# Small operations of a hyperbolic attention front moved to GpSimd, with a minimum as the exponential's bias and no loop

## The chip, the cores and the metric

One core of one Trainium2 chip. The metric is the device time of one execution in microseconds; it is the median of several runs. The engines are TensorE (PE, with its weight loads as PEld), VectorE (DVE), ScalarE (ACT), GpSimd (POOL) and the DMA queue of SyncE (SP). Each has its own program, and they meet at semaphores.

## What is computed

The kernel runs a small network of ten stages over 16 sequences of 256 tokens with 128 features. The change touches only the first stage, an attention with 16 heads of 8 features whose score mixes a Euclidean and a hyperbolic part. Cut to what matters:

```
q, k, v = heads(x @ Wqkv.T + bqkv)
alpha = sigmoid(x @ Walpha.T);  spike = sigmoid(x @ Wimp.T) > threshold
qn = q / max(norm(q), 1e-12) * sigmoid(qk_scale) * 1.5        # the same for k
q_hyp = expmap0(qn)     # sinh(n)*u/n, then time = sqrt(1 + sum(space*space))
inner = -q_hyp[0]*k_hyp[0] + q_hyp[1:] @ k_hyp[1:]
dist = arccosh(max(-inner, 1 + 1e-6))
scores = (1 - alpha) * (q @ k.T)/sqrt(8) - alpha * dist**2 / curv_k
attn = softmax(where(causal, scores, -inf)) * spike
y = (attn @ v) @ Wout.T + bout
```

## The kernel before

All activations stay in SBUF in the tensor X (128 partitions, 32 tiles of 128 tokens and a pad). `hyperbolic_attention_stage` handles one sequence in one call of `body(b, par)`. A body has eight units, u = 0 to 7. A unit is one tile of 128 queries against four heads, and keys cover 128 tokens for u below 4 and 256 for u from 4 on, so that its arrays are 512 or 1024 wide.

A unit passes through the engines with lags. In iteration u:

- PE computes the inner product of unit u into SI. DVE (`excess`, L1830 and L1833) turns it into an argument in `ww`.
- ACT (`root`, L1609 and L1611) takes a root as log and exponential. GpSimd (`argument`, L1423) adds `dd` to it.
- ACT (`distance`, L1620 and four L1627) finishes the distance of unit u-2.
- DVE (`scores`, four L1843) takes Euclidean score less distance of unit u-3, with a running maximum in `top`; L1848 negates the maximum into `negtop`. ACT (`exponentials`, four L1638) uses `negtop` as bias.
- PE transposes the probabilities of unit u-5 (L1481), DVE (L1870) and ACT (L1599) copy them out of PSUM, and PE multiplies them with v (L1525).

Between these parts stand jobs, which all use one PSUM bank M and so go one after another: "x" (transpose the normalised input), "f" (the projection, which DVE adds a bias to and writes into F), "s" (transpose the operands of a sequence, read by ACT at L1564 and DVE at L1710), "u", "w" and "o" (the output). `Jobs` fixes at which unit each runs, and for which sequence.

The front prepares the operands of the sequence two ahead. `front_operands(j, par, piece)` has six pieces, all in DVE's program. Piece 0 (norms) comes after unit 3, pieces 1 to 4 after units 4 to 7, and piece 5 after unit 0 of the next body. They are about 40 small instructions, mostly 64 elements wide, where nearly each waits for the one before on the semaphore `front`. ACT takes part twice: `inverse_roots` (L1577, L1579) after unit 4 waits for piece 1, and after unit 7 for piece 4. The units and pieces lie in program order, so an engine that waits in a piece also holds back its next unit.

`over_sequences` writes out bodies 0 and 15 and an epilogue, and puts the bodies 1 to 14 in a hardware loop of seven turns with two bodies each. In that loop semaphore values are computed with register instructions. Finished operands go through DRAM (`bounce`, on SP) and come back as stacks for PE.

Of the kernel before, what the change touches and what calls it, by code (L numbers as in the profile page):

```python
# [1232 lines left out]
def hyperbolic_attention_stage(nc, g, w, name):  # L1233
# [8 lines left out]
    with ExitStack() as ctx:  # L1242
# [23 lines left out]
        top, negtop = sb("top", [P, PRING, HC]), sb("negtop", [P, PRING, HC])  # L1266
# [7 lines left out]
        sig_ready, front, logs_ready, roots_ready, hi_ready, parts_ready = (sem(n) for n in (  # L1274
            "sigmoid_exp_ready", "front_steps", "root_logs_ready", "roots_ready", "hi_ready", "parts_ready"))
# [4 lines left out]
        e_ready, top_ready, neg_ready, exp_done = (sem(n) for n in ("e_ready", "top_ready", "neg_ready", "exp_done"))  # L1280
# [48 lines left out]
        STEPS_N, STEPS_A, STEPS_SA, STEPS_R, STEPS_Z, STEPS_S = 2, 9, 14, 16, 16 + 5 + 4, 16 + 5 + NSERIES + 1 + 6  # L1329
        STEPS = STEPS_S + 5  # L1330

        with nc.Block() as block:
            @block.sync
            def _(sp):
# [30 lines left out]
                bounce(0, True, counts(0, 0))  # L1365
                bounce(1, True, counts(1, 1))
                bounce(0, False, counts(2, 0))
                with sp.Fori(0, (NB - 2) // 2) as i:
                    odd, even = counts(i * 2 + 3, 1), counts(i * 2 + 4, 0)
                    bounce(1, False, odd)  # L1370
                    bounce(0, False, even)

                sp.wait_ge(parts_out, 32 * (NB + 1))
                for i in range(2):
                    sp.wait_ge(st_in[i], 16 * NIN * (NB // 2 + 1 - i))

            @block.gpsimd
            def _(pool):
# [32 lines left out]
                for i in range(2):  # L1411
                    c = Chain(pool, zeroed, 5 + 2 * i)
                    c(nc.gpsimd.memset(vp[i][:, :, :, :], 0.0))
                    c(nc.gpsimd.memset(vp[i][:, :, :, 8:9], 1.0))

# [8 lines left out]

                for k in range(2):
                    split_parts(0, 0, k)
                moments_pool(pool, g, st, 1, LATER)
                moments_done(pool, st, 1)

                def body(b, par):  # L1430
                    for u in range(UN):
                        last = isinstance(b, int) and b == NB
                        if u == 0 and not last:
                            x_normalise(b + 2, par)
                        argument(b, u)
                        if u in (1, 2) and not last:
                            split_parts(b + 1, par ^ 1, u - 1)

                over_sequences(pool, body, body)

            @block.tensor
            def _(pe):
                pe = Engine(pe)
                pe.wait_ge(w_in, 16 * len(loads))

# [39 lines left out]
                def products(out, par, kind, v, nk, mask):  # L1485
                    t, c = v // NC, v % NC
                    out = out[:, 0:HC * nk].rearrange("p (h k) -> p h k", h=HC)
                    for i in range(HC // 2):
# [3 lines left out]
                        if mask:  # L1492
                            ins = nc.tensor.matmul(o2[:, :, t * P:(t + 1) * P], g.identb[:, :], g.maskb[:, :, :],
# [11 lines left out]
                def euclid(b, u, par):  # L1505
# [3 lines left out]
                    pe.wait_ge(top_ready, n)  # L1509
# [32 lines left out]
                over_sequences(pe, body, body)  # L1542

            @block.scalar
            def _(act):
# [23 lines left out]
                def sigmoid_exp(j, par):  # L1569
                    act.wait_ge(front, j * STEPS + STEPS_N)  # L1570
# [11 lines left out]
                def v_copy(j, par):  # L1582
                    act.wait_ge(front, j * STEPS + STEPS_N)
# [46 lines left out]
                def exponentials(b, u):  # L1630
# [44 lines left out]
                over_sequences(act, body, body)  # L1675

            @block.vector
            def _(dve):
# [22 lines left out]
                def read(kind, k, j, par, n):  # L1701
                    if kind == "f":
                        dve.wait_ge(m_ready, n + 1)
                        dve.wait_ge(v_ready, j - 1)
                        v_.tensor_tensor(F[par][:, k, :], M[:, 0:NCOL], ball[:, :], ALU.add).then_inc(m_read, 1)
# [11 lines left out]

# [13 lines left out]
                def front_operands(j, par, piece):  # L1731
# [3 lines left out]
                    space = squares[1]  # L1735
                    first = sq[:, :, :].rearrange("p t (k d) -> p (t k) d", d=8)[:, :, 0]
                    c = Chain(dve, front, j * STEPS + (0, STEPS_N, STEPS_A, STEPS_R, STEPS_Z, STEPS_S)[piece])

                    def refine(i):

# [769 lines left out]
```

## Time and profile before

| | us |
|---|---|
| median of 3 runs | 4035.05 (4028.68 to 4040.04) |
| the profiled execution | 4043.77 |
| its span | 4042.1 |
| busy: PE, DVE, ACT, GpSimd | 2938.5, 2632.9, 1961.9, 1451.2 |

The profile's first part says that DVE is busy 65% of the whole span. Its second part cuts the span into 40 slices; in the first eleven DVE shows 6 to 8 tenths, and they are the stage that is changed. A timeline row gives start, duration, engine, line, operation, output and inputs, and how often it came in a row; in brackets stands the idle time before it, and who ended it. A row of stretches gives the stretch, its length, and for PE, PEld, DVE, ACT and GpSimd the busy time and the count, then the granted clock of TensorE, the share of the DMA engines and GB/s. A row of waits reads: who waited for whom, total us, times, longest.

### The profile page before, as it was taken

Reading aid. Unit: us, or ns where it says so; the run is one execution under the profiler, and the core shown is the slowest. Engines: PE = TensorE matmul, PEld = TensorE weight load, DVE = VectorE, ACT = ScalarE, POOL = GpSimd, SP = SyncE. Lnnn points to the kernel's source line nnn. Section 1 sums busy time; section 2 is a strip of 40 time slices with the busy share of each in tenths; the row PEclk is TensorE's granted clock in tenths of the full one; section 3 lists DMA queues with packets and bytes.
Section 4 is the critical chain, followed back from the end, with each engine's and each line's share of the span. In section 5 each row is a group of like instructions: output and inputs, shape, how many; then the busy total and the mean of one; then the engine's idle time right before and its main releaser. Section 6 shows DMA issues by size and latency. Waiting matters only on the chain. (4 is left out here: it accounts for less than half of the span.)

```text
span 4042.1 us, 73416 instructions
## 1 busy us (share of the span) xinstructions
PE 2938.5 (73%) x21810; PEld 1755.8 (43%) x21810; DVE 2632.9 (65%) x6297; ACT 1961.9 (49%) x4461; POOL 1451.2 (36%) x1648
## 2 busy tenths in 40 slices
PE   2555555555558869949968868969999995569955
PEld 1233333323224436524433436637777673434434
DVE  6888888888846736645536755666666664546644
ACT  2777777777726641025525652015454542335533
POOL 4332332333243420042234322045555555632145
PEclk9565656666669979969978988979999997879978
DMA  2221212122134410034424420010000000044300
GB/s 58 39 48 24 47 24 47 32 39 40 32 56 71 68 26 1 0 61 72 64 40 67 71 45 1 1 37 1 0 0 0 0 0 12 4 72 71 53 13 21
DMA packets 230934, 137.39 MB, mean 34 GB/s; under 512 B 24112, under 2 KB 227440, under 8 KB 230384
## 3 DMA queue, kind: packets, MB, share of 16 engines
q1 hardware_dynamic: 230640, 134.00, 19.0%
q8 instruction: 119, 1.95, 0.2%
q14 instruction: 175, 1.43, 0.2%
HBM read 91.71 MB, written 40.63 MB: 33 GB/s over the span
## 5 line engine op out<-in xcount | busy, mean ns | idle before, releaser
L740 DVE TENSOR_REDUCE s_negmax<-s_S 128x4 f32<-128x1024 f32 (+1 forms) x512 | 552.9, 1089 | 299.9 <-PE s_S L618 149.9
L674 ACT ACTIVATE s_probsT<-s_S 128x1024 f32<-128x1024 f32 (+1 forms) x512 | 466.7, 918 | 395.6 <-PE s_S L638 210.9
L1423 POOL TENSOR_TENSOR s_ww<-s_ww,s_dd 128x512 f32<-128x512 f32 (+1 forms) x128 | 233.8, 1827 | 691.2 <-ACT s_ww L1611 691.2
L218 POOL TENSOR_TENSOR rstd<-rstd,neghalf 128x36 f32<-128x36 f32 (+3 forms) x24 | 109.7, 4573 | 586.6 <-DVE rstd L200 407.7
L1086 ACT ACTIVATE s_probs<-s_S,s_negmax 128x256 f32<-128x256 f32 (+1 forms) x512 | 209.5, 434 | 147.2 <-DVE s_negmax L1187 147.2
L943 POOL TENSOR_TENSOR s_probs<-s_probs,s_rinv 128x512 f32<-128x512 f32 (+1 forms) x128 | 188.5, 1473 | 249.7 <-DVE s_rinv L1197 247.0
L2012 PE MATMUL s_Y<-s_w,s_hid 128*128 128x512 f32 x512 | 235.0, 602 | 0.0
L500 POOL CAST s_mparts<-s_negmax 128x32 bf16<-128x32 f32 x64 | 13.5, 211 | 615.5 <-DVE s_negmax L740 494.7
L1481 PE MATMUL s_PT<-ident,s_probs 128*128 128x128 f32 x768 | 165.3, 376 | 87.2 <-DVE s_probsT L1870 87.2
L632 PE MATMUL s_S<-s_qst,s_kst 51*128 51x256 bf16 (+1 forms) x2048 | 190.2, 266 | 50.3 <-DMA s_qst<-s_mT 35.8
L1490 PE MATMUL s_SI<-s_kst,s_qst 96*128 96x256 bf16 (+1 forms) x256 | 92.5, 459 | 177.5 <-DVE s_dd L1830 158.3
L1638 ACT ACTIVATE s_probs<-s_probs,s_negtop 128x256 f32<-128x256 f32 (+1 forms) x512 | 189.6, 441 | 56.6 <-DVE s_negtop L1848 56.1
L1187 DVE TENSOR_REDUCE s_negmax<-s_S 128x4 f32<-128x512 f32 (+1 forms) x128 | 122.5, 957 | 132.6 <-PE s_S L1029 129.5
L611 PE MATMUL s_S<-s_kst,s_qst 48*128 48x256 bf16 (+1 forms) x2048 | 196.0, 274 | 9.0 <-DVE s_negmax L740 6.0
L1627 ACT ACTIVATE s_ww<-s_ww,s_SA 128x256 f32<-128x256 f32 (+1 forms) x512 | 191.0, 443 | 17.4 <-ACT s_ww L1620 4.4
L550 PE MATMUL s_MA<-s_probsT,s_vp 128*32 128x256 f32 (+1 forms) x3072 | 191.5, 368 | 2.4 <-issue 1.9
L1481 PEld LDWEIGHTS s_PT<-ident,s_probs 128*128 128x128 f32 x768 | 130.9, 197 | 142.8 <-issue 126.1
L2141 DVE SCALAR_TENSOR_TENSOR s_acc<-s_Y,s_weight,s_acc 128x128 f32<-128x128 f32 x448 | 133.2, 345 | 89.1 <-PE s_Y L2012 86.5
L2054 ACT ACTIVATE s_gate<-s_GA 128x1024 f32<-128x1024 f32 x32 | 32.8, 1025 | 308.7 <-PE s_GA L1998 292.0
L2253 PE MATMUL s_ZT<-ident,s_zs 128*128 128x128 f32 x256 | 62.9, 333 | 137.0 <-POOL s_zs L2231 128.7
L1830 DVE TENSOR_SCALAR s_dd<-s_SI 128x512 f32<-128x512 f32 (+1 forms) x128 | 122.3, 956 | 45.9 <-issue 19.1
L1843 DVE CUSTOM_DVE_ANT_0 s_probs<-s_SE,s_ww 128x256 f32<-128x256 f32 (+1 forms) x512 | 151.0, 350 | 0.0
(329 smaller groups left out, 7726.7 us busy)
## 6 DMA issues: line engine op xcount, KB each, us to landing
scratch<-s_parts SPq DMA_DIRECT2D x98, 384.0 KB, 2.6
s_kst<-scratch SPq DMA_DIRECT2D x1176, 32.0 KB
s_qst<-scratch SPq DMA_DIRECT2D x768, 32.0 KB
s_qst<-scratch SPq DMA_DIRECT2D x204, 64.0 KB
X<-x SPq DMA_DIRECT2D x4, 512.0 KB, 6.3
s_qst<-s_mT SPq DMA_DIRECT2D x128, 12.0 KB
s_w<-moe_w SPq DMA_DIRECT2D x2, 1024.0 KB, 5.2
out<-X SPq DMA_DIRECT2D x4, 512.0 KB, 4.9
```

What stands on the lines that cost most here:

```text
L550: ins = nc.tensor.matmul(M[32 * h:32 * h + 32, q0:T], vp[j % 2][:, kt, HC * k + h, :], probsT[:, p % PRING, h % 2, kt * T:(kt + 1) * T - q ...
L611: ins = nc.tensor.matmul(out[:, hh, i * T:i * T + nk], qst[buf][r, 2 * c4 + i, t * P:(t + 1) * P], kst[buf][r, 2 * c4 + i, 0:nk], start=i ...
L632: ins = nc.tensor.matmul(out[:, hh, kt * T:(kt + 1) * T - q0], kst[buf][r, c, kt * P:(kt + 1) * P], qst[buf][r, c, q0:T], start=kt == 0, s ...
L674: nc.scalar.activation(probsT[:, p % PRING, :, 0:n], scores_view("e", p)[:, :, 0:n], ACT.Exp).then_inc(exp_done, 1)
L740: v_.tensor_reduce(out=negmax[:, j % 2, t, :, 2 * c4:2 * c4 + 2], in_=view, axis=AX, op=ALU.max, negate=True).then_inc(max_ready, 1)
L943: nc.gpsimd.tensor_tensor(pr, pr, rinv[:, r, :].unsqueeze(2).broadcast_to([P, HC, nk]), ALU.mult).then_inc(norm_done, 1)
L1086: ins = nc.scalar.activation(probs[:, r, h, 0:keys(u) * P], v[:, h // 2, h % 2, :], ACT.Exp, bias=negmax[:, r, h:h + 1], accum_out=rowsum[ ...
L1423: nc.gpsimd.tensor_tensor(x, x, dd[:, u % DRING, 0:nk], ALU.add).then_inc(arg_ready, 1)
L1481: ins = nc.tensor.transpose(PT[kt][:, h * P:(h + 1) * P], probs[:, v % PRING, h, kt * P:(kt + 1) * P], g.ident[:, :])
L1627: ins = nc.scalar.activation(y, y, ACT.Square, scale=sa)
L1638: ins = nc.scalar.activation(y, y, ACT.Exp, bias=negtop[:, r, h:h + 1])
L2012: ins = nc.tensor.matmul(Y[half][:, :], hid[:, par, HK + kk, t * P:(t + 1) * P], w2[:, kk, half * 4 * P:(half + 1) * 4 * P], start=kk == 0 ...
```

## The change

1. Pieces 1 to 5 of the front move from DVE's program into GpSimd's, at the same places of a body: after `argument` of units 4 to 7, and ahead of `x_normalise` in unit 0. Piece 0 stays on DVE as `norms`. The two steps on the sigmoid and the spike comparison stay there too, as `gates` after unit 4. Where DVE's form did two operations on two tensors in one instruction, GpSimd has two instructions.
2. `scores` computes distance less score with a running minimum in `low`. The exponential takes scale -1 and `low` as its bias, so that L1848 and the semaphore `neg_ready` go. A mask with the opposite sign, `maskp`, is made by GpSimd at the start, and PE waits for it before its first instruction (`zeroed`, 11).
3. The loop goes: `every_sequence` writes out all 17 bodies on every engine. SP issues one bounce less.

```diff
+def every_sequence(body):
+    for b in range(NB + 1):
+        body(b, b % 2)
...
+                c = Chain(pool, zeroed, 9)
+                c(nc.gpsimd.memset(maskp[:, :, :], 0.0))
+                c(nc.gpsimd.affine_select(out=maskp[:, :, :], in_=maskp[:, :, :], compare_op=ALU.is_ge, fill=-MASKED,
+                                          base=0, pattern=[[0, 2], [-1, P]], channel_multiplier=1))
+
+                def front_operands(j, par, piece):
...
+                    def refine(i):
+
+                        x, y_, a = squares[i][:, :, :], roots[i][:, :, :], work[i][:, :, :]
+                        pool.wait_ge(roots_ready, 2 * j + i + 1)
+                        c(nc.gpsimd.tensor_tensor(a, y_, y_, ALU.mult))
+                        c(nc.gpsimd.tensor_tensor(a, a, x, ALU.mult))
+                        c(nc.gpsimd.tensor_scalar(a, a, -0.5, 1.5, ALU.mult, ALU.add))
+                        c(nc.gpsimd.tensor_tensor(y_, y_, a, ALU.mult))
+
+                    if piece == 1:
+                        pool.wait_ge(norms_ready, 5 * j + 5)
...
+                        for k in range(NSERIES - 1, NSERIES - 4, -1):
+                            c(nc.gpsimd.tensor_scalar(fl(gz), fl(gz), C[k], None, ALU.add))
+                            c(nc.gpsimd.tensor_tensor(fl(gz), fl(gz), fl(z), ALU.mult))
...
+                pool.wait_ge(setup, 10)
+                for piece in range(1, 6):
+                    front_operands(0, 0, piece)
                 for k in range(2):
                     split_parts(0, 0, k)
+                for piece in range(1, 5):
+                    front_operands(1, 1, piece)
                 moments_pool(pool, g, st, 1, LATER)
                 moments_done(pool, st, 1)
...
                         if u == 0 and not last:
+                            front_operands(b + 1, par ^ 1, 5)
                             x_normalise(b + 2, par)
                         argument(b, u)
                         if u in (1, 2) and not last:
                             split_parts(b + 1, par ^ 1, u - 1)
-
-                over_sequences(pool, body, body)
+                        if u in (4, 5, 6, 7) and not last:
+                            front_operands(b + 2, par, u - 3)
+
+                every_sequence(body)
...
                 pe.wait_ge(w_in, 16 * len(loads))
+                pe.wait_ge(zeroed, 11)
...
-                    act.wait_ge(neg_ready, n + 1)
+                    act.wait_ge(low_ready, n + 1)
                     for h in range(HC):
                         y = probs[:, r, h, 0:nk]
-                        ins = nc.scalar.activation(y, y, ACT.Exp, bias=negtop[:, r, h:h + 1])
+                        ins = nc.scalar.activation(y, y, ACT.Exp, scale=-1.0, bias=low[:, r, h:h + 1])
...
-                                out=probs[:, r, h, 0:nk], in0=SE[:, part], in1=x[:, part], scale=1.0, scalar=MASKED,
-                                op0=ALU.subtract, op1=ALU.max, accum_out=top[:, r, h:h + 1])
-                        ins.then_inc(top_ready, 1)
-                        dve.wait_ge(top_ready, en + 1)
-                        v_.tensor_scalar(negtop[:, r, :], top[:, r, :], -1.0, None, ALU.mult).then_inc(neg_ready, 1)
+                                out=probs[:, r, h, 0:nk], in0=x[:, part], in1=SE[:, part], scale=1.0, scalar=-MASKED,
+                                op0=ALU.add, op1=ALU.min, accum_out=low[:, r, h:h + 1])
+                        ins.then_inc(low_ready, 1)
...
-                        if u == 0 and not last:
-                            front_operands(b + 1, par ^ 1, 5)
-                        if u in (3, 4, 5, 6, 7) and not last:
-                            front_operands(b + 2, par, u - 3)
-
-                over_sequences(dve, body, body)
+                        if u == 3 and not last:
+                            norms(b + 2, par)
+                        if u == 4 and not last:
+                            gates(b + 2)
+
+                every_sequence(body)
```

PE at the start of the stage. `s_xs` is the normalised input, `s0_zeroed` the semaphore that GpSimd raises as it clears buffers. Before:

```order
L1451 MATMUL s_M<-ident,s_xs 128x128 [waits s0_xs_ready,s0_weights_in]
L1451 MATMUL s_M<-ident,s_xs 128x128
L1453 MATMUL s_M<-s_wall,s_xnT 128x401 [waits s0_job_read] x2
L1460 MATMUL s_M<-ident,s_ops 128x128 [waits s0_front_steps,s0_job_read]
L1461 MATMUL s_M<-ident,s_F 128x128
```

After:

```order
L1545 MATMUL s_M<-ident,s_xs 128x128 [waits s0_xs_ready,s0_zeroed,s0_weights_in]
L1545 MATMUL s_M<-ident,s_xs 128x128
L1547 MATMUL s_M<-s_wall,s_xnT 128x401 [waits s0_job_read] x2
L1554 MATMUL s_M<-ident,s_ops 128x128 [waits s0_front_steps,s0_job_read]
L1555 MATMUL s_M<-ident,s_F 128x128
```

The first transpose has one more wait, and all of PE's program stands behind it.

DVE at the end of the last body, after the scores of its unit 7. Before (`s_gz` and the rows to `s_ops` are piece 4, `s_probsT` is the next unit's copy):

```order
L1729 TENSOR_TENSOR X<-X,s_M 128x128
L1797 SCALAR_TENSOR_TENSOR s_gz<-s_gz,s_z 128x64 x2
L1799 TENSOR_SCALAR s_gz<-s_gz 128x64
L1801 TENSOR_TENSOR s_rn<-s_rn,s_gz 128x64
L1802 TENSOR_TENSOR s_gz<-s_gz 128x64
L1803 TENSOR_TENSOR s_squares<-s_squares,s_gz 128x64
L1804 TENSOR_SCALAR s_squares<-s_squares 128x64
L1806 TENSOR_SCALAR s_rn<-s_rn 128x2x16
L1808 TENSOR_TENSOR s_ops<-s_F,s_rn 128x256 x2
L1870 COPY s_probsT<-s_PT 128x512
```

After:

```order
L1867 ISA s_probs,s_low<-s_ww,s_SE 128x256
L1867 ISA s_low 128x1
L1822 TENSOR_TENSOR X<-X,s_bo 128x128
L1824 TENSOR_TENSOR X<-X,s_M 128x128
L1892 COPY s_probsT<-s_PT 128x512
```

Ten instructions between the output's addition and the next copy have left DVE.

GpSimd from unit 7 of one body to unit 1 of the next. Before, in the loop (`s_ww` is the argument, L51 are register instructions):

```order
L1423 TENSOR_TENSOR s_ww<-s_ww,s_dd 128x1024
L1393 ISA
L1393 TENSOR_TENSOR s_xc<-X,mean 128x256
L51 REGISTER_ALU
L1395 REGISTER_ALU
L1395 TENSOR_TENSOR s_xs<-s_xc,rstd 128x256
L51 ISA
L1423 TENSOR_TENSOR s_ww<-s_ww,s_dd 128x512
```

After (piece 4 down to the row with `s_F`, piece 5 from the row after it to `x2x32`):

```order
L1508 TENSOR_TENSOR s_ww<-s_ww,s_dd 128x1024 [waits s0_root_ready,s0_front_steps]
L1476 TENSOR_SCALAR s_gz<-s_gz 128x64
L1477 TENSOR_TENSOR s_gz<-s_gz,s_z 128x64 [waits s0_front_steps]
...
L1487 TENSOR_TENSOR s_ops<-s_F,s_rn 128x256 [waits s0_front_steps]
L1487 TENSOR_TENSOR s_ops<-s_F,s_rn 128x256
L1433 TENSOR_TENSOR s_root_work<-s_roots 128x64 [waits s0_roots_ready,s0_front_steps]
...
L1496 TENSOR_TENSOR s_ops<-s_squares,s_roots 128x2x32 [waits s0_front_steps]
L1394 TENSOR_TENSOR s_xc<-X,mean 128x256 [waits s0_xs_ready,s0_front_steps]
L1396 TENSOR_TENSOR s_xs<-s_xc,rstd 128x256 [waits s0_centred]
L1508 TENSOR_TENSOR s_ww<-s_ww,s_dd 128x512 [waits s0_root_ready] x2
```

Seventeen small instructions now stand between the argument of unit 7 and that of unit 0, with a wait for ACT's roots among them.

## Rows read from the trace of the kernel before

**Rows 1.** Stretches: the stage, two bodies in the loop, the body written out.

```profile
0.00:1125.00 1125.00, 595.15 (x3540) 331.83 (x3540) 937.62 (x2585) 790.77 (x1699) 355.21 (x258) 0.65 0.20 39
193.36:323.90 130.54, 72.22 (x440) 40.51 (x440) 111.49 (x304) 97.98 (x210) 40.20 (x28) 0.63 0.20 37
1040.86:1101.98 61.12, 33.65 (x216) 19.02 (x216) 54.91 (x153) 48.94 (x106) 18.81 (x12) 0.64 0.19 39
```

**Rows 2.** Waits of ACT in the body written out, 1040.86 to 1102 us.

```profile
ACT s_roots L1577 <- DVE s_ops L1808: 7.5, 2, 4.2
ACT s_ww L1609 <- DVE s_ww L1833: 3.8, 2, 2.4
ACT s_roots L1577 <- DVE s_squares L1772: 2.6, 1, 2.6
ACT s_probs L1638 <- DVE s_negtop L1848: 1.7, 2, 1.4
```

**Rows 3.** Timeline of ACT: first work after a turn, and roots around the written-out body.

```profile
652.91 1.15 ACT L1620 ACTIVATE s_ww<-s_ww,s_one 128x1024 f32<-128x1024 f32 x1 [3.41 <-issue]
...
1040.86 0.26 ACT L1577 ACTIVATE s_roots<-s_squares 128x64 f32<-128x64 f32 x1 [4.17 <-DVE s_ops L1808]
...
1101.98 0.26 ACT L1577 ACTIVATE s_roots<-s_squares 128x64 f32<-128x64 f32 x1 [3.31 <-DVE s_ops L1808]
```

**Rows 4.** Forms and durations of DVE's line 1848.

```profile
L1848 DVE TENSOR_SCALAR s_negtop<-s_top x128: 170/170/2280, 94.2 to 1112.5; 128x4 f32<-128x4 f32 x128
```

**Rows 5.** Timeline of GpSimd in the second stage: small and 256-wide operations in a chain.

```profile
1184.09 0.21 POOL L500 CAST s_mparts<-s_negmax 128x32 bf16<-128x32 f32 x1 [4.77 <-DVE s_negmax L740]
1184.38 0.24 POOL L501 TENSOR_TENSOR s_mres<-s_negmax,s_mparts 128x32 f32<-128x32 f32 x1
...
1191.15 0.61 POOL L466 TENSOR_TENSOR s_xc<-X,mean 128x256 f32<-128x256 f32 x1
1191.85 0.61 POOL L468 TENSOR_TENSOR s_xs<-s_xc,rstd 128x256 f32<-128x256 f32 x1
```

**Rows 6.** Groups by line and form: the wide argument on GpSimd.

```profile
L1423 POOL TENSOR_TENSOR s_ww<-s_ww,s_dd 128x1024 f32<-128x1024 f32 x64 | 151.8, 2372 | 384.4 <-ACT s_ww L1611 384.4
```

**Rows 7.** Timeline of ACT in units 6 and 7 of the body written out.

```profile
1087.90 1.28 ACT L1638 ACTIVATE s_probs<-s_probs,s_negtop 128x128 f32<-128x128 f32 x4 [0.26 <-DVE s_negtop L1848]
...
1089.55 1.14 ACT L1620 ACTIVATE s_ww<-s_ww,s_one 128x1024 f32<-128x1024 f32 x1
1090.72 1.71 ACT L1627 ACTIVATE s_ww<-s_ww,s_SA 128x256 f32<-128x256 f32 x4
1094.78 1.06 ACT L1609 ACTIVATE s_ww<-s_ww 128x1024 f32<-128x1024 f32 x1 [2.36 <-DVE s_ww L1833]
```

**Rows 8.** Timeline of the head of the stage, several engines.

```profile
2.42 0.42 POOL L144 TENSOR_SCALAR_AFFINE_SELECT maskb<-maskb 128x256 bf16<-128x256 bf16 x1
...
15.41 0.69 PE L1451 MATMUL s_M<-ident,s_xs 128*128 128x128 f32 x2 [15.41 <-DMA s_curv<-l0a_log_k]
...
32.72 0.15 POOL L1414 MEMSET s_vp<- 128x32 f32 x1
...
42.35 0.27 DVE L1817 TENSOR_TENSOR s_ops<-s_squares,s_roots 128x64 f32<-128x64 f32 x1
...
47.87 0.69 PE L1451 MATMUL s_M<-ident,s_xs 128*128 128x128 f32 x2 [1.41 <-DVE s_resid L1710]
...
53.14 0.58 DVE L1705 TENSOR_TENSOR s_F<-s_M,s_ball 128x401 f32<-128x401 f32 x1 [1.80 <-PE s_M L1453]
...
56.42 0.19 DVE L1762 TENSOR_TENSOR s_sal<-s_sg,s_curv 128x32 f32<-128x32 f32 x1
...
75.37 5.45 POOL L218 TENSOR_TENSOR rstd<-rstd,neghalf 128x32 f32<-128x32 f32 x1 [25.20 <-DVE rstd L204]
...
82.40 0.66 PE L1451 MATMUL s_M<-ident,s_xs 128*128 128x128 f32 x2 [9.46 <-POOL s_xs L1395]
```

**Rows 9.** Timeline of DVE: one operation of piece 4 that nothing disturbs.

```profile
1100.22 0.23 DVE L1802 TENSOR_TENSOR s_gz<-s_gz 128x64 f32<-128x64 f32 x1
```

More of the change, by code:

```diff
@@ L1363, in bounce @@
                                              ).then_inc(st_in[par], 16)
[L1365 to L1373, printed above, removed]
+                for j in range(NB):
+                    bounce(j % 2, j < 2, counts(j, j % 2))
+                sp.wait_ge(parts_out, 32 * NB)
                 for i in range(2):
-                    sp.wait_ge(st_in[i], 16 * NIN * (NB // 2 + 1 - i))
+                    sp.wait_ge(st_in[i], 16 * NIN * (NB // 2))
             @block.gpsimd
@@ L1582, in v_copy @@
                 def v_copy(j, par):
-                    act.wait_ge(front, j * STEPS + STEPS_N)
+                    act.wait_ge(norms_ready, 5 * j + 2)
                     if isinstance(j, int) and j < 2:
@@ L1673, in body @@
                             v_copy(b + 1, par ^ 1)
-                over_sequences(act, body, body)
+                every_sequence(body)
             @block.vector
@@ L1729, in read, with gates @@
                         v_.tensor_tensor(dst, dst, M[:, 0:P].unsqueeze(1), ALU.add).then_inc(m_read, 1)
-                def front_operands(j, par, piece):
+                def gates(j):
+                    c = Chain(dve, norms_ready, 5 * j + 2)
+                    dve.wait_ge(sig_ready, j + 1)
+                    c(v_.tensor_scalar(sg[:, :, :], sg[:, :, :], 1.0, None, ALU.add))
+                    c(v_.reciprocal(sg[:, :, :], sg[:, :, :]))
+                    c(v_.tensor_scalar(SPK[:, bass.ds(j * TT, TT)], sg[:, :, H], thr[:, 0:1], None, ALU.is_gt))
@@ L1733, in front_operands, with norms @@
+                def norms(j, par):
                     f = F[par]
                     fl = lambda x: x[:, :, :].rearrange("p t k -> p (t k)")
[L1735 to L1739, printed above, removed]
-                        x, y_, a = squares[i][:, :, :], roots[i][:, :, :], work[i][:, :, :]
-                        dve.wait_ge(roots_ready, 2 * j + i + 1)
-                        c(v_.tensor_tensor(a, y_, y_, ALU.mult))
-                        c(v_.tensor_tensor(a, a, x, ALU.mult))
-                        c(v_.tensor_scalar(a, a, -0.5, 1.5, ALU.mult, ALU.add))
-                        c(v_.tensor_tensor(y_, y_, a, ALU.mult))
@@ L1819, in front_operands @@
-                    if isinstance(j, int):
-                        assert c.n == j * STEPS + done, (c.n, done)
+                    c = Chain(dve, norms_ready, 5 * j)
+                    dve.wait_ge(m_read, after_front(j, "f", 1))
+                    dve.wait_ge(front, (j - 1) * STEPS + STEPS_S)
+                    qk = f[:, :, 0:2 * P]
+                    c(v_.tensor_tensor(sq[:, :, :], qk, qk, ALU.mult))
+                    c(v_.tensor_reduce(out=fl(n2), in_=sq[:, :, :].rearrange("p t (k d) -> p (t k) d", d=8),
+                                       axis=AX, op=ALU.add))
@@ L1874, in _ @@
                     if (kind, k) == ("f", 1):
-                        for piece in range(6 - j):
-                            front_operands(j, j, piece)
+                        norms(j, j)
+                        gates(j)
                 halves_vector(dve, g, st, g.X, LATER)
```

137 lines of the change are left out of this document (65 added, 72 removed).

## The prediction

> **What bounds the kernel now.** I read the page first, to see where the changed stage lies: it is the first 1125 of 4042.1 us [rows 1], and only there does the change act. Inside it I compared stretches. A pair of bodies in the hardware loop takes 130.54 us, so 65.27 for a sequence; the last body, written out without a loop, does the same work in 61.12 [rows 1]. DVE is busy 54.91 us of that one, ACT 48.94, GpSimd 18.81, PE 33.65. DVE looks like the bound, but I price the change by the waits of ACT: ACT does something in every unit, and each of its waits ends on DVE. In the written-out body it waits 7.5 us for piece 4 of the front (4.2 of them belong to the body before, so 3.3), 2.6 for piece 1, 3.8 for the second line of `excess` and 1.7 for `negtop` [rows 2]. That is 11.4; the other 49.7 of the 61.12 us are ACT's own work with its small gaps. A body can't be shorter than that while ACT's work stays as it is, and it stays.
>
> So the question for a body is which waits ACT has afterwards. The sum has three terms: the loop, the head of the stage, the waits.
>
> **The loop.** Writing out bodies 1 to 14 makes them like the last body: 14 x (65.27 - 61.12) = 58 us less. What goes is the stop at the turn, 3.41 us on ACT [rows 3] in every second body, and some 2.5 us a body of register instructions between waits. Bodies 15 and 16 already follow one another without a turn, so the gain is measured, not hoped for. More instructions are fetched in a straight line; the rows around the last body show no stop for that (1101.98 waits for DVE) [rows 3], so I add nothing.
>
> **The head.** PE now waits for `maskp`, and GpSimd makes that after it has cleared the stacks and `vp`. Its last clearing ends at 32.87 us; a memset and a select of 256 columns follow, at most 0.42 each [rows 8]. So PE's first transpose moves from 15.41 to 33.7 us. From there I follow the chain with the steps of sequence 1, which are undisturbed: transpose to the second write of F is 5.85 us (47.87 to 53.72), from there to the end of the gates 2.7 (to 56.42) [rows 8], which makes 42.3. Pieces 1 to 5 on GpSimd cost 15.4 (below), ACT's four short root operations between them 1.3, which makes 59.0. Before, piece 5 ended at 42.62, and the gates of sequence 1 were done 13.8 us after [rows 8]: 72.8 now. Behind these stand pieces 1 to 4 of sequence 1 with one pair of roots (14.3), the power of 5.45 us, piece 5 (1.75) and `x_normalise` (1.3): 95.6. PE began that transpose at 82.40 before [rows 8]. The head costs **13 us**. DVE's statistics, which ran in that time, are ready earlier than the power can start.
>
> **The pieces on GpSimd.** The trace has no operation of 64 columns on GpSimd, and no `tensor_scalar` at all. In a chain, where each waits for the one before, an operation of 32 columns takes 0.29 us from start to start, with one input as with two (0.21 and 0.24 busy), and one of 256 columns 0.70 (0.61 busy) [rows 5]. These are the bounds for 64 columns. I take 0.35, since 64 is far nearer to 32: 0.29 plus 32/224 of the difference. Then piece 1 (6 instructions) is 2.0 us, piece 2 (7) 2.7, piece 3 (12) 4.2, piece 4 (12, two of them 256 wide) 4.7, piece 5 (5) 1.75: 15.4 us a sequence. GpSimd's busy time goes from 19 to 32 us a body, far from full. Its order matters, not its sum.
>
> The port adds to this. `negtop`, 4 columns, takes 0.17 us and up to 2.28 when it begins beside GpSimd's argument [rows 4]: it is held until the other is done. The same can hit a piece on GpSimd while DVE runs its second `excess` line. I charge 0.5 or 0.6 us for each of pieces 1, 3 and 4. The Trainium skill, page "SBUF — State Buffer", section "Who interferes with whom", says that the two engines share one port pair as an exclusive lock, held for a whole instruction by whoever started first. By that rule the trace agrees, with its 2.28 against 0.17.
>
> **The waits of ACT after.** In each, GpSimd first finishes the wide argument (2.37) [rows 6], which it can begin only when ACT's root is done.
>
> - After unit 4, ACT waits for piece 1. GpSimd: 2.37 + 2.0 + 0.5 for the port + 0.2 for two handovers = 5.05. ACT has its exponentials meanwhile, 1.2 (four of 128 columns) [rows 7]. Wait **3.9**, before 2.6.
> - After unit 7, ACT waits for piece 4. From the end of root 6, GpSimd needs 0.15 + 2.37 + 4.2 (piece 3) + 0.6 = 7.3 before it can take argument 7; ACT ends root 7 after 1.65 (1087.90 to 1089.55) + 2.8 for the distance + 2.05 for the root [rows 7] = 6.5. So argument 7 starts 0.8 late, and piece 4 is done 2.37 + 4.7 + 0.6 + 0.1 = 7.8 later, at 15.1. ACT has 1.6 us of exponentials and waits from 8.1: **7.0**, before 3.3.
> - In unit 0, `x_normalise` now stands behind piece 5. From the start of the roots: 0.6 + 1.75 + 1.3 + 0.7 on PE = 4.4; ACT comes to read x after 0.45 + 2.8. Wait **1.15**, before none.
> - For `excess` ACT no longer waits: without its pieces DVE is ahead in units 4 to 7, where the 3.8 us lay. `negtop` is gone. In unit 2 DVE's scores still end about 0.55 after ACT's root, since DVE there waits for ACT's read of job "s": **0.55**, where 1.7 were.
>
> Sum 12.6 against 11.4, so a body is 62.3 us instead of 61.12. Over 16 bodies that is **19 us more**. What DVE is freed of is cover: without it the two pieces on which ACT waits would still be there. DVE's `min` form and ACT's scale of -1 cost nothing new, as they are operands of the same instructions; should the form cost DVE a little, it has over 10 us of slack a body. The removed bounce on SP is behind everything.
>
> **Sum.** -58 + 13 + 19 = -26 us on the span of 4042.1, so 4016 there, and 4018 for that execution's 4043.77. The median of the runs is 8.7 below that execution: **4009 us**.
>
> **The rivals.**
>
> *Slower: GpSimd's small operations are dearer.* 35 of the moved instructions (pieces 1, 3, 4, 5) lie on ACT's path. If their pace is 0.44 rather than 0.35, a body gets 3.2 us longer, the kernel 50: 4059. It decides from 0.42, where 35 x 0.07 x 16 is 39 us and the whole turns 13 to the slow side. At the upper bound of 0.70 it would be above 4150. For it: constants in `tensor_scalar`, inputs with a stride and in-place chains are not in any row. Against: one input was no dearer than two [rows 5]. On DVE such an operation takes 0.23 us [rows 9]. The Trainium skill, page "GPSIMD Engine Reference", section "4.1 Engine selection", calls elementwise work with two inputs about twice as slow on GpSimd as on VectorE. By that rule each would be busy some 0.46, and the time a little over 4059; it speaks against this change, and its case is this rival.
>
> *Faster: nothing is held and the small ones cost as 32 columns.* 0.06 less for 29 of them and no port charge is 3.4 us a body, 54 us: 3955. For it: DVE's `excess` may run before the pieces begin.
>
> *The port eats it.* Freed DVE runs its second `excess` line (up to 1.2 us) just when ACT ends a root, so that the argument itself starts late. Three times 0.7 us a body is 34 us: 4043, no difference.
>
> *Writing out doesn't pay.* If straight code stops for instructions as often as the loop did, the 58 us stay: 4067. Against it is the last body [rows 1].
>
> **Chances.** Forecast 0.42, dearer small operations 0.22, faster case 0.18, port 0.13, loop 0.05. About 0.3%, 12 us, can be told from no change. Faster: the forecast but for a rest of 0.02, the faster case, and 0.03 of the port, 0.61. Slower: 0.19 of the dear case and the loop, 0.24. The rest, 0.15, is the same. The range runs from the faster case, 3955, to just below the last rival, 4065; the forecast's own is 3985 to 4023.
>
> **What would show it.** Body to body, 62 us everywhere, without the turn's 3.4. GpSimd's chained operations 0.35 apart. ACT's wait before its roots near 3.9 and 7.0, ended by GpSimd; no wait for DVE in units 4 to 7. PE's first transpose at 33.7 and the third at 95.6. It would be wrong if a body falls under 60 us or goes over 64, or if waits appear for DVE where I have it ahead.

## The result and the profile after

The changed kernel takes 4050.9 us (median of 10 runs, 4045.2 to 4060.1) where the kernel before, run beside it on the same chip, takes 4038.7 (10 runs, 4028.7 to 4048.1). The ratio is 1.0034, with a 95% interval of 1.0020 to 1.0047: slower by 12 us, just over the 0.3% that can be told from no change. The forecast was 4009, faster by 0.65%.

The profiled execution has a span of 4058.4 us, 16.3 more than the one before. First, stretches of it (columns: start and end, length, then busy time and count of PE, weight loads, DVE, ACT and GpSimd, granted clock, DMA share, GB/s): the stage, and two bodies.

```profile
0.00:1130.00 1130.00, 515.41 (x3540) 317.42 (x3540) 642.89 (x1792) 784.21 (x1699) 647.65 (x1011) 0.71 0.19 37
485.70:613.56 127.86, 63.20 (x440) 39.64 (x440) 77.67 (x215) 97.13 (x211) 73.31 (x113) 0.68 0.20 38
```

Against [rows 1], DVE went from 937.6 to 642.9 us in the stage and from 111.5 to 77.7 in two bodies. ACT has the same work (97.1 against 98.0). The two bodies take 127.9 instead of 130.5. Almost 300 us of DVE's work left the stage, and the stage isn't shorter: a freer DVE alone gave ACT nothing.

How long a body is can be read from ACT's sigmoid, which it does once a body. The rows give the count, the durations in ns and the first and last start in the window, of before and of after:

```profile
L1571 ACT ACTIVATE s_sg<-s_F x12: 217/220/222, 156.3 to 872.6; 128x34 f32<-128x34 f32 x12
```
```profile
L1665 ACT ACTIVATE s_sg<-s_F x12: 216/219/225, 178.3 to 879.3; 128x34 f32<-128x34 f32 x12
```

716.3 and 701.0 us for eleven bodies are 65.1 and 63.7 us. (All lengths of a body below are read in this way.) ACT's waits in a body of after, from its timeline (start, us, line, operation; in brackets the idle time before it and what ended it):

```profile
489.97 1.71 ACT L1732 ACTIVATE s_probs<-s_probs,s_low 128x256 f32<-128x256 f32 x4 [0.46 <-DVE s_low L1867]
...
507.30 0.28 ACT L1671 ACTIVATE s_roots<-s_squares 128x96 f32<-128x96 f32 x1 [4.59 <-POOL s_squares L1452]
534.33 0.26 ACT L1671 ACTIVATE s_roots<-s_squares 128x64 f32<-128x64 f32 x1 [7.97 <-POOL s_ops L1487]
539.06 0.38 ACT L1654 ACTIVATE s_xnT<-s_M 128x256 f32<-128x256 f32 x1 [1.42 <-PE s_M L1545]
```

With 0.24 for a transpose that is 14.7 us, so ACT's own work and gaps are 49.0 of 63.7. The waits for `excess` of [rows 2] are gone, and of the 1.7 for `negtop` 0.46 are left, for `low`. The two waits for roots, 2.6 and 3.3 before, are 4.6 and 8.0. GpSimd's program there shows why:

```profile
501.62 2.35 POOL L1508 TENSOR_TENSOR s_ww<-s_ww,s_dd 128x1024 f32<-128x1024 f32 x1 [4.38 <-ACT s_ww L1705]
504.07 0.25 POOL L1442 TENSOR_TENSOR s_sal<-s_sg,s_curv 128x32 f32<-128x32 f32 x1
504.41 0.33 POOL L1445 TENSOR_SCALAR s_oma<-s_sg 128x32 f32<-128x32 f32 x1
504.82 0.77 POOL L1447 TENSOR_TENSOR s_ops<-s_F,s_oma 128x128 f32<-128x128 f32 x2
505.65 1.16 POOL L1450 TENSOR_SCALAR s_squares<-s_sal 128x32 f32<-128x32 f32 x1
506.90 0.36 POOL L1452 TENSOR_SCALAR s_squares<-s_n 128x64 f32<-128x64 f32 x1
...
518.46 2.62 POOL L1508 TENSOR_TENSOR s_ww<-s_ww,s_dd 128x1024 f32<-128x1024 f32 x1 [1.26 <-ACT s_ww L1705]
521.04 0.40 POOL L1463 TENSOR_TENSOR s_squares<-s_n,s_sq 128x64 f32<-128x64 f32 x1
...
526.62 2.34 POOL L1508 TENSOR_TENSOR s_ww<-s_ww,s_dd 128x1024 f32<-128x1024 f32 x1
528.92 0.37 POOL L1476 TENSOR_SCALAR s_gz<-s_gz 128x64 f32<-128x64 f32 x1
529.38 0.32 POOL L1477 TENSOR_TENSOR s_gz<-s_gz,s_z 128x64 f32<-128x64 f32 x1
...
533.09 1.21 POOL L1487 TENSOR_TENSOR s_ops<-s_F,s_rn 128x256 f32<-128x256 f32 x2
```

From 518.46 to 534.30 GpSimd doesn't stop: argument, piece 3 (5.5 us), argument, piece 4 (5.4). ACT stands from 526.36. Ten small operations of piece 4 take 4.17 us, 0.42 each from start to start. The wide argument goes first each time, though ACT reads it only two units later.

The head (timelines of PE, then GpSimd):

```profile
33.66 0.66 PE L1545 MATMUL s_M<-ident,s_xs 128*128 128x128 f32 x2 [33.66 <-POOL s_maskp L1418]
...
61.70 0.45 PE L1554 MATMUL s_M<-ident,s_ops 128*128 128x128 f32 x1 [22.75 <-POOL s_ops L1496]
...
101.31 0.66 PE L1545 MATMUL s_M<-ident,s_xs 128*128 128x128 f32 x2 [10.55 <-POOL s_xs L1396]
```
```profile
42.41 0.25 POOL L1442 TENSOR_TENSOR s_sal<-s_sg,s_curv 128x32 f32<-128x32 f32 x1 [8.84 <-DVE s_SPK L1832]
```

Against [rows 8] the third transpose of x starts 18.9 us later.

Last, where the stage ends. GpSimd's first memset of the next stage (line 455 before, 461 after), count, ns, first and last start:

```profile
L455 POOL MEMSET s_zero<- x4: 99/100/100, 1126.8 to 3530.2; 128x1 f32 x4
```
```profile
L461 POOL MEMSET s_zero<- x4: 98/98/98, 1132.3 to 3544.8; 128x1 f32 x4
```

So the stage is 5.5 us longer, and 10.8 of the 16.3 us arose behind it, in code that the change didn't touch: from that memset to the end of the span it is 2915.3 us before and 2926.1 after. These are single executions: the one of after lies 9.2 us above its kernel's median and the one of before 5.1, so by the medians it is some 7 us and not 10.8.

### The profile page after: what moved, and what is told of

It is laid out like the page before. It is cut to its first block and busy times, and to the rows that moved or that the text cites. A ratio compares the mean times of both kernels' runs of the same rounds, so it can differ in the third digit from the quotient of the medians.

```text
span 4058.4 us, 70866 instructions
## 1 busy us (share of the span) xinstructions
PE 2867.8 (71%) x21810; PEld 1740.4 (43%) x21810; DVE 2338.6 (58%) x5508; ACT 1953.8 (48%) x4461; POOL 1741.6 (43%) x2401
## 3 DMA queue, kind: packets, MB, share of 16 engines
q1 hardware_dynamic: 226384, 131.64, 18.8%
q14 instruction: 142, 1.16, 0.1%
## 5 line engine op out<-in xcount | busy, mean ns | idle before, releaser
L1545 PE MATMUL s_M<-ident,s_xs 128*128 128x128 f32 x36 | 11.9, 435 | 288.8 <-POOL s_xs L1396 253.7
L1732 ACT ACTIVATE s_probs<-s_probs,s_low 128x256 f32<-128x256 f32 (+1 forms) x512 | 189.2, 440 | 6.8 <-DVE s_low L1867 6.8
L1575 PE MATMUL s_PT<-ident,s_probs 128*128 128x128 f32 x768 | 147.4, 346 | 61.9 <-DVE s_probsT L1892 45.1
L2076 ACT ACTIVATE s_gate<-s_GA 128x1024 f32<-128x1024 f32 x32 | 32.8, 1024 | 312.2 <-PE s_GA L2020 295.8
L1575 PEld LDWEIGHTS s_PT<-ident,s_probs 128*128 128x128 f32 x768 | 122.3, 182 | 95.1 <-issue 71.6
L1857 DVE SCALAR_TENSOR_TENSOR s_ww<-s_dd 128x512 f32<-128x512 f32 (+1 forms) x128 | 152.4, 1191 | 4.4
```

Of the source, the lines that this page charges most:

```text
L1575: ins = nc.tensor.transpose(PT[kt][:, h * P:(h + 1) * P], probs[:, v % PRING, h, kt * P:(kt + 1) * P], g.ident[:, :])
L1732: ins = nc.scalar.activation(y, y, ACT.Exp, scale=-1.0, bias=low[:, r, h:h + 1])
```

## The experiments

Ratios are to the kernel before on the same chip, with 95% intervals. A body is the mean of 11 to 14.

**written_out.** The kernel before, the loop alone written out:

```diff
-                over_sequences(dve, body, body)
+                every_sequence(body)
```

> The kernel before with only the loop of the hyperbolic stage written out; the front stays on DVE, negtop stays. Theory A (the loop costs what the last body showed): 14 bodies go from 65.27 to 61.1 us, so 58 us less than before in the stage; in time 4038.7 - 58 = 3981. If the later, unchanged stages also get the 11 us that the changed kernel's profile shows between 1480 and 3545 us, 3992. Theory B (straight code doesn't pay, stops for instructions take the place of the turns): bodies stay near 65 and the time near 4039. Half way, at 63 us a body, 4010.

Measured: 3993.6 us, ratio 0.9888 (0.9873 to 0.9903), 45 us less. A body is 61.6, so 3.7 less than 65.27 [rows 1]; the stage ends 46 us sooner (1080.8), the rest of the program takes 2911.9. Theory A in kind, at eight tenths of its size. ACT's sigmoid and its wait for the second roots in this run (count, ns and starts; total, times, longest):

```profile
L1572 ACT ACTIVATE s_sg<-s_F x13: 215/218/220, 156.9 to 895.8; 128x34 f32<-128x34 f32 x13
```
```profile
ACT s_roots L1578 <- DVE s_ops L1809: 36.5, 9, 4.1
```

The body of 61.12 us that I took as the measure is shorter than these: ACT waits 3.3 us for these roots in it, but 4.2 in the body before it [rows 3], and 4.1 here.

**front_on_vector.** The changed kernel without its move: pieces on DVE, the rest of the change kept, mask made first.

```diff
-                    c = Chain(pool, front, j * STEPS + (0, 0, STEPS_A, STEPS_R, STEPS_Z, STEPS_S)[piece])
+                    c = Chain(dve, front, j * STEPS + (0, STEPS_N, STEPS_A, STEPS_R, STEPS_Z, STEPS_S)[piece])
...
-                        c(nc.gpsimd.tensor_tensor(a, y_, y_, ALU.mult))
+                        c(v_.tensor_tensor(a, y_, y_, ALU.mult))
```

> Written out, with the minimum as the exponential's bias (negtop gone) and the mask made first on GpSimd, but the front's pieces back on DVE. It is the changed kernel without its move to GpSimd. Theory A (the move to GpSimd is what spoils the change: ACT waits 4.55 and 7.96 us for GpSimd's pieces where it waited 2.6 and 3.3 for DVE's): the body falls below 61.1 by the 1.7 us that ACT waited for negtop, so 59.4 to 60.5, and the time is 3955 to 3975, 75 to 95 us below the changed kernel's 4050.9. Theory B (something else than the move costs, the new bias and min form or the length of the program): it stays above 4010.

Measured: 3957.3, ratio 0.9804 (0.9790 to 0.9817). A body is 59.8 us; ACT waits as before for its roots, and only 0.5 for the minimum:

```profile
ACT s_roots L1583 <- DVE s_ops L1814: 46.1, 11, 4.2
ACT s_ww L1615 <- DVE s_ww L1839: 37.3, 21, 2.3
ACT s_roots L1583 <- DVE s_squares L1778: 23.7, 11, 2.6
ACT s_probs L1644 <- DVE s_low L1849: 5.0, 11, 0.5
```

(Waits of ACT from 300 to 940 us: total, times, longest.) Theory A. Writing out and the minimum are worth 82 us together; the move to GpSimd takes 85 back (against mask_first, below, which makes the mask at the same place). Of these 85, 72 are in the stage (it ends at 1050.5 here and at 1122.9 there), 10 of them in the head, where the third transpose of x starts at 82.2 and 92.2. The scores with the minimum cost DVE what they cost with the maximum, 413 ns here against 417 before for 256 columns.

**mask_first.** The changed kernel, `maskp` made ahead of the statistics and the clearing:

```diff
-                c = Chain(pool, zeroed, 9)
-                c(nc.gpsimd.memset(maskp[:, :, :], 0.0))
...
                 nc.gpsimd.memset(spare[:, :], 0.0).then_inc(t_copied[1], 1)
+                c = Chain(pool, zeroed, 1)
+                c(nc.gpsimd.memset(maskp[:, :, :], 0.0))
...
-                pe.wait_ge(zeroed, 11)
+                pe.wait_ge(zeroed, 3)
```

> The changed kernel with maskp made first in GpSimd's program, ahead of the statistics and the clearing, so that PE waits for three counts of zeroed and not for eleven. Theory A: PE's first transpose comes back from 33.7 to about 16 us, but GpSimd can begin piece 1 only when its clearing is done, at 32.9 + 0.8 us, where it now begins it at about 42.5; so only about 8 us are won: third transpose of x 93 instead of 101.3, time 4043. Theory B (the whole delay of PE's start is lost time): 18 us, 4033. Theory C (the head is covered by something else, the statistics of the later tiles): no change, 4051.

Measured: 4042.0, ratio 1.0005 (0.9994 to 1.0016), about 9 us less than the changed kernel.

```profile
15.45 0.69 PE L1545 MATMUL s_M<-ident,s_xs 128*128 128x128 f32 x2 [15.45 <-DMA s_curv<-l0a_log_k]
...
92.24 0.66 PE L1545 MATMUL s_M<-ident,s_xs 128*128 128x128 f32 x2 [11.16 <-POOL s_xs L1400]
```

Theory A: PE starts 18.2 us sooner, but piece 1 starts at 32.98 instead of 42.41, as it stands behind the clearing in GpSimd's program. Of the head's 18.9 us, half is the mask; the other half (92.24 against 82.40) is the pieces' place and pace on GpSimd.

**short_piece4.** The changed kernel, two orders of the power series left out, which is four chained operations less in piece 4. That changes the output, so this kernel serves for the time alone:

```diff
-                        for k in range(NSERIES - 4, 0, -1):
-                            c(nc.gpsimd.tensor_scalar(fl(gz), fl(gz), C[k], None, ALU.add))
-                            c(nc.gpsimd.tensor_tensor(fl(gz), fl(gz), fl(z), ALU.mult))
```

> The changed kernel with four of the eleven chained steps of piece 4 left out (two orders of the power series; the output is then less exact). Two one-input operations of 0.45 us and two two-input ones of 0.40 us from start to start are 1.7 us. Theory A (GpSimd's pieces are on the path to ACT's roots): 1.7 us less in each of 16 bodies and twice in the head, 27 to 30 us, time 4023; ACT's wait after unit 7 falls from 7.96 to 6.3. Theory B (the wait is set by something else): 4045 to 4051.

Measured: 4024.9, ratio 0.9964 (0.9950 to 0.9977), 26 to 28 us less. A body is 62.1, 1.6 less, and ACT's longest wait after unit 7 is 6.4 instead of 8.0:

```profile
ACT s_roots L1668 <- POOL s_ops L1484: 51.0, 8, 6.4
```

So the operations of piece 4 lie on the path one to one, at 0.40 us each.

**roots_later** and **later_and_mask.** ACT asks for the roots later; nothing else but the place of `x_normalise` changes. The second adds the mask made first.

```diff
+                            x_normalise(b + 2, par)
                             front_operands(b + 1, par ^ 1, 5)
-                            x_normalise(b + 2, par)
...
+                            if place == 2 and u == 5 and not last:
+                                inverse_roots(b + 2, 0)
+                            if place == 2 and u == 0 and 0 < b < NB:
+                                inverse_roots(b + 1, 1)
...
-                        if u in (4, 7) and not last:
-                            inverse_roots(b + 2, u // 7)
```

> The changed kernel with ACT's two pairs of root operations moved later on ACT alone: the first from the end of unit 4 to unit 5 ahead of root, the second from the end of unit 7 to unit 0 of the next body ahead of root (and x_normalise ahead of piece 5 on GpSimd). The same instructions, GpSimd's pieces included. Theory A (GpSimd isn't too slow, it is waited for too early): GpSimd has 4 to 5 us more before ACT asks, so the waits of 4.55 and 7.96 us go. ACT's own work and gaps are 63.74 - 14.9 = 48.9 us a body; with some rest of waits 51 to 54 us a body, 10 to 12.7 less in 16 bodies, time 3850 to 3890. Theory B (GpSimd's pieces are a chain that the body can't be shorter than, or ACT only waits elsewhere, for the job s): 62 us a body or more, time above 4015.

> Roots later and the mask made first. If the head's saving adds to the other as it stood alone (9 us), it is 9 us below the kernel with roots later alone. If the head is then covered by something else, no difference between the two.

Measured: 3987.9, ratio 0.9857 (0.9842 to 0.9872), and with the mask 3978.0, 0.9832 (0.9819 to 0.9846). The mask's 10 us add. The body falls only to 59.7. ACT's waits from 300 to 860 us:

```profile
ACT s_xnT L1654 <- PE s_M L1545: 66.9, 9, 7.4
ACT s_roots L1671 <- POOL s_squares L1452: 26.4, 10, 2.6
```

Between the theories: the wait of 8.0 became one of 7.4 for the transpose of x, since `x_normalise` stands behind piece 4 on GpSimd. I had counted that queue in one place and not in the next.

**vector_later.** The same later roots, pieces on DVE (edit as in roots_later, on front_on_vector).

> The front's pieces on DVE, written out, minimum as bias, mask first, and ACT's roots later in the same way. In the same kernel without the later roots ACT waited 4.2 and 2.2 us for DVE's pieces and 3.4 us for excess in a body of 59.8 us, and DVE was busy 53.8 of them. Theory A (then DVE is the bound, so that here the move to GpSimd pays): bodies of 56 to 58 us, time 3957 - 16 x 2.8 = 3912, above the kernel with roots later and the front on GpSimd. Theory B (the roots' place is all, the engine of the front nothing): both at the same time, 3880 or less.

Measured: 3961.6, ratio 0.9795 (0.9781 to 0.9809), the same as front_on_vector. A body is 59.4 and DVE is busy 90% of it:

```profile
300.00:860.00 560.00, 331.88 (x2072) 186.59 (x2073) 504.64 (x1359) 463.47 (x988) 192.75 (x134) 0.63 0.21 39
```

ACT's waits for roots shrank from 6.5 us a body to 1.2, and those for `excess` grew from 3.5 to 6.4. Here DVE is close to the bound, and the body is longer than the 56 to 58 us that I had for it; that DVE bounds it is read from its share and from what ACT waits for, and wasn't tried by itself. The place of the roots alone helps only if the front is off DVE.

**padded.** mask_first with 64 one-column memsets at the end of the stage in DVE's program:

```diff
+                for i in range(64):
+                    v_.memset(pad[:, i:i + 1], 0.0)
```

> The kernel with the mask first, and 64 one-column memsets in DVE's program at the end of the stage (some 4 to 6 us of DVE's time beside the next stage's loading). It asks whether the later, unchanged stages depend on where their code lies in DVE's program. Theory A (they do): the two stops of 5.2 us of DVE in the first expert stage, which wait for nothing that the profile shows, change their length or place, and the time of the later stages moves by 3 to 10 us. Theory B (they don't): the same two stops of 5.2 us, and the time is that of mask_first, 4042, plus 0 to 6.

Measured: 4041.7, ratio 0.9996 (0.9985 to 1.0008). By the ratios that is 0.1% less than mask_first, which the intervals don't tell apart. But the stops moved (the first part of theory A). DVE's waits from 1500 to 1740 us in after, and the timeline of DVE of padded at the same place:

```profile
DVE s_acc L2148 <- issue: 10.2, 2, 5.1
```
```profile
1601.85 0.29 DVE L2150 TENSOR_TENSOR s_acc<-XP,s_SH 128x128 f32<-128x128 f32 x1 [0.34 <-issue]
1646.68 0.29 DVE L2150 TENSOR_TENSOR s_acc<-XP,s_SH 128x128 f32<-128x128 f32 x1 [0.32 <-issue]
```

After and mask_first stop twice for 5.1 us in the first expert stage, padded for 0.3, as the kernel before does, and 2.9 twice in the second one. Over all that follows the stage, such stops of DVE before `s_acc` are, in after and in before (total, times, longest):

```profile
DVE s_acc L2148 <- issue: 10.8, 4, 5.1
```
```profile
DVE s_acc L2126 <- issue: 6.3, 4, 2.8
```

They are 10.8 to 11.2 us in all nine kernels with the front on GpSimd and nothing added to DVE's program, and 6.3 to 6.6 in the other five. So unchanged code stops elsewhere when what stands ahead of it in DVE's program has another length. What that does to the time stays within a few us.

**x_early.** later_and_mask, `x_normalise` done in unit 3, where GpSimd idles:

```diff
-                            x_normalise(b + 2, par)
...
+                        if u == 3 and b + 3 < NB + PAD:
+                            x_normalise(b + 3, par ^ 1)
```

> later_and_mask (3978.0) with one thing more: x_normalise, which stood on GpSimd behind piece 4 of the body before, is done for the sequence after in unit 3, where GpSimd idles. In roots_later ACT waits 7.4 us a body for the transpose of x, which waits for x_normalise. Theory A (x was late only because piece 4 stood ahead of it): the 7.4 us go, but ACT then stands before the second roots, for which piece 4 is done some 2.1 us before x was (0.7 for PE, 1.3 for x_normalise): the wait there is 5.3 and a body gains 2.1 us, time 3978 - 34 = 3944. Theory B (the wait for x was one of its own): the whole 7.4 us, time 3860.

Measured: 3927.1, ratio 0.9724 (0.9701 to 0.9746), a body 57.15. Theory A: ACT's wait for x is gone, and 5.1 us for piece 4 stand in its place. The gain is 2.6 us a body where 2.1 were counted.

**pieces_ahead.** mask_first, pieces 1 to 4 ahead of their unit's argument, roots at their old places:

```diff
+                        if u in (4, 5, 6, 7) and not last:
+                            front_operands(b + 2, par, u - 3)
                         argument(b, u)
...
-                        if u in (4, 5, 6, 7) and not last:
-                            front_operands(b + 2, par, u - 3)
```

> The kernel with the mask first (4042) with one thing more: GpSimd does each of pieces 1 to 4 ahead of the argument of its unit and not behind it. ACT reads an argument only two units later. Roots at their old places. Theory A (the wide argument, 2.35 us, is what stands in the way; GpSimd's pace matters less than its order): after unit 4 the wait falls by up to 2.35; piece 3 starts 3.8 us sooner (it needs only piece 2), so piece 4 ends 3.8 sooner; together 6.1 us a body, 98 in all, time 3944. If the gates come from DVE only after ACT's root of unit 4, nothing is won there, and it is 61 us, 3981. Theory B (GpSimd's pieces are simply too long): under 1 us a body, above 4026.

Measured: 3955.8, ratio 0.9796 (0.9776 to 0.9817), 84 us less than mask_first; a body is 58.45, 5.4 less. ACT's waits in one body:

```profile
545.01 0.26 ACT L1671 ACTIVATE s_roots<-s_squares 128x64 f32<-128x64 f32 x1 [3.79 <-POOL s_ops L1487]
551.41 0.39 ACT L1654 ACTIVATE s_xnT<-s_M 128x256 f32<-128x256 f32 x1 [3.08 <-PE s_M L1545]
...
581.50 0.28 ACT L1671 ACTIVATE s_roots<-s_squares 128x96 f32<-128x96 f32 x1 [2.65 <-POOL s_squares L1452]
```

Theory A. 8.0 became 3.8 and 4.6 became 2.7, the same instructions in another order; 1.7 us went to x, which now stands behind the late argument.

**all_together** and **argument7_later.** x_early and pieces_ahead in one; then the argument of unit 7 behind piece 5 as well:

```diff
                             front_operands(b + 1, par ^ 1, 5)
+                        if u == 0:
+                            argument(b - 1, 7)
...
-                        argument(b, u)
+                        if u < 7:
+                            argument(b, u)
```

> x_early and pieces_ahead together: mask first, roots later, x_normalise in unit 3, each piece ahead of the argument of its unit. Front still on GpSimd, with the same instructions. Counted along GpSimd's order from the measured pieces (3.3, 2.9, 5.5, 5.4 and 1.9 us), ACT waits 0.4 us before the first roots and about 1 before the second: 48.9 + 1.5 + 0.5 for job s = 51 us a body, 8.8 less than roots_later, time 3978 - 140 = 3838. Rival (a ring through GpSimd and PE, or DVE's excess waiting for the later arguments): 55 us or more, above 3900.

> all_together (3890) with the argument of unit 7 moved behind piece 5, into unit 0 of the next body. In all_together piece 5 waits 1.8 us for that argument, and ACT then 2.0 for the job s. Theory A: ACT's wait for s falls from 2.0 to near 0, while its distance of unit 7, read in unit 1, is in time within 0.4 us: 1.5 us a body, 24 in all, 3866. Theory B (DVE's excess, which waits for that argument to free dd, then becomes late and ACT's root of unit 1 waits for it): no gain, 3890 or more.

Measured: 3890.1, ratio 0.9632 (0.9613 to 0.9651), a body 53.85; and 3868.5, ratio 0.9568 (0.9553 to 0.9583), a body 52.9. The first lies between its theories: ACT waits 2.3 us before the second roots and 2.0 for the job s, where 1 and 0.5 were counted. The second did what was expected: the wait for s is gone, the distance of unit 7 waits 0.6. What is left (ACT, 300 to 810 us):

```profile
ACT s_roots L1676 <- POOL s_ops L1487: 20.7, 9, 2.6
ACT s_probs L1737 <- DVE s_low L1874: 7.3, 20, 0.5
ACT s_ww L1719 <- POOL s_ww L1508: 5.4, 9, 0.6
```

This version beats both kernels, by 4.3% against before.

## Why the prediction was wrong

- **The loop, 58 us.** Right in kind. A body is 3.7 us shorter by written_out, which would be 52 in 14 bodies, and the stage is 46 shorter. So 12 are missing, 6 of them because the last body was too short as a measure; the other 6 don't arrive at the end of the stage.
- **The head, 13 us.** 18.9. PE's first transpose (33.7) and the start of piece 1 (42.4 for 42.3) came within 0.1 us. What followed was too short: the job s at 61.70, where pieces 1 to 5 with ACT's roots were to end at 59.0, and the same again in sequence 1. The pieces alone took 17.6 us in each of the two, for 15.4, which is 4.4 of the 5.9 us.
- **The pieces, 0.35 us an operation.** This is the step that failed, the term that I interpolated from 32 and 256 columns. Measured are 0.41 for two inputs (0.32 busy) and 0.455 for a constant (0.37 busy), at 64 columns. The pieces are 3.2, 2.9, 5.5, 5.4 and 1.8 us, together 18.8; of that the port took 0.9 in piece 1 and 0.4 in piece 3, none in piece 4. So it is 17.5 against 15.4 for the pieces, and 1.3 against 1.7 for the port. Pieces 1, 3, 4 and 5, for which ACT waits, are 1.5 us a body dearer than forecast with the port counted in, 25 us in 16 bodies, and 29 with the head.
- **The waits, 12.6 us.** 14.7: 4.6 for 3.9, 8.0 for 7.0, 1.4 for 1.15, 0.46 for 0.55; no wait for `excess`, as forecast. Which waits there would be, and what would end them, came out; their sizes follow mostly from the pieces. ACT's own part is 49.0 for 49.7. A body is 63.7 for 62.3, and 16 x 1.4 = 22 us; what the loop gave less than forecast is mostly in this sum.
- **Behind the stage, 0 us.** Not thought of at all. By the medians the changed kernel is 12.2 us slower, and its stage is 5.5 longer, so some 7 us belong here. mask_first says the same: 2.9 slower by the medians, with a stage 3.9 shorter. In the same way it is 1 to 15 us, 7.5 in the mean, for the nine kernels with DVE's long stops, and -5.5 to 2.0 for written_out, front_on_vector, vector_later and padded, which have the shorter ones. That fits the stops (padded), which are 4.5 us more in after than in before, but doesn't prove that they are the cause, and the rest I can't name. Single profiles say less: from the stage's end to the span's end they have 2896 us (front_on_vector) to 2930 (roots_later), but executions of one kernel lie up to 23 us apart (padded, 4029.4 to 4052.7).

By the medians, -26 forecast, +22 in the bodies, +6 in the head and +7 behind the stage is +9; 12.2 were measured, and 3 are left over. By this count the pace of the small operations (29 us) took the gain of 26; that they lie on the path one to one is shown for piece 4 (short_piece4) and read from the timelines for the others. The stage alone came out 5.5 us longer, which is 0.14% and within what can't be told from no change; what came behind it made the kernel measurably slower. Had I had the pace right and nothing else, the forecast would have been no difference, and still not slower.

**The rivals.** The dear case came half true. Chained small operations of 64 columns lie at its 0.44, between 0.41 and 0.455, but over all 42 instructions the excess is 2.1 us, 0.05 for each and not 0.09; with less from the port and from ACT's own part, 1.4 us a body where it had 3.2. The Trainium skill, page "GPSIMD Engine Reference", section "4.1 Engine selection", has two-input elementwise work about twice as slow there as on VectorE. Here it is 0.32 us against 0.23 [rows 9], 1.4 times, and an operation with one input and a constant is dearer yet, 0.37 against 0.20 on DVE (line 1804 of before). I put that rule on every operation, though it speaks of two inputs. With 0.46 for the 21 operations with two tensors, DVE's 0.20 for the other 14, which the rule leaves alone, and 0.09 between them, it is 0.44 each, and the time an estimated 4059: the right sign, but a price for two inputs that is too high here. The port's own rival came to nothing: the wide argument takes 2.41 us in the mean and took 2.38 before. That writing out doesn't pay is refuted, and so is the faster case.

What I priced well and looked at too little is the order. I wrote down that GpSimd first finishes the wide argument, 2.37 us, took it as given, and did not ask whether anyone needed the argument so soon. That order was worth 84 us (pieces_ahead against mask_first), the missed pace some 29 by the count above.

## What to carry to other kernels

When work goes to another engine, write down for each consumer when it asks, and sort the new queue by that: here the same instructions on the same engines give 4051 or 3869 us. A lighter engine shortens nothing while a third one waits for a chain that only changed its place. Price small operations of a chain from start to start at their own size and form; if the trace lacks the form, let the dear end have the weight.

## What the runs showed of the hardware

The port works against DVE too. DVE's second line of `excess`, both inputs in SBUF, takes 1226 ns for 1024 columns before, 1225 in front_on_vector and 1454 after; its first line, which reads PSUM, is unchanged (1225 and 1220). Groups by form, 150 to 1050 us, of after:

```profile
L1857 DVE SCALAR_TENSOR_TENSOR s_ww<-s_dd 128x1024 f32<-128x1024 f32 x56 | 81.4, 1454 | 1.9
...
L1854 DVE TENSOR_SCALAR s_dd<-s_SI 128x1024 f32<-128x1024 f32 x56 | 68.3, 1220 | 1.0
```

The delay is on the side of whoever comes second. `squares` on line 1450 starts at 505.65, 0.36 us after that second line of DVE, and is held for 0.87 us (1.16 against 0.29 for the same number of columns on line 1485). DVE's comparison of two columns starts 0.21 us after the wide argument on GpSimd and takes 2.16 us, where it took 0.23 in the head of before:

```profile
501.83 2.16 DVE L1832 TENSOR_SCALAR s_SPK<-s_sg,s_thr 128x2 f32<-128x2 f32 x1
```

The Trainium skill, page "SBUF — State Buffer", section "Who interferes with whom", says that whoever issues first gets the shared pair for the whole instruction, and the other blocks. The trace agrees.

On GpSimd an operation with a constant is dearer than one with two tensors (groups by form of after, 42 of each):

```profile
L1471 POOL TENSOR_SCALAR s_gz<-s_gz 128x64 f32<-128x64 f32 x42 | 15.5, 369 | 3.6
L1472 POOL TENSOR_TENSOR s_gz<-s_gz,s_z 128x64 f32<-128x64 f32 x42 | 13.4, 319 | 3.5
```

With two operations and two constants (line 1435) it is only 0.24 us, so it isn't the constant as such; what it is, no run here tells. That was not tried.
